# Routed rows gathered by token number instead of scattered, with norm, routing and shared expert interleaved, in a two-layer gated transformer on one Trainium2 core

### What does this kernel compute?

```python
n = layernorm(x)                                    # every token
scores = softmax(n @ gate_w.T)                      # 8 experts
top_vals, top_idx = top_k(scores, 2)                # two experts for each token
y = sum over its two e of top_val * (silu(n @ w1[e] + b1[e]) * (n @ w3[e] + b3[e])) @ w2[e] + b2[e]
z = silu(n @ sw1 + sb1) * (n @ sw3 + sb3) @ sw2 + sb2       # the shared expert, every token
x = x + tanh(g_ffn[0]) * (y + z)
```

### What was edited?

What it does, part by part:

- **No scatter.** `sorted_x`, the zeroing (memset, 17 DMAs of SP) and the 64 indirect DMAs are gone. SP stores each batch of normed tokens to DRAM in token order (`normed_x`, 16 DMAs of 256 KB). Before a tile is computed, POOL gathers its 128 rows by token number (`gather`): 72 indirect DMAs into `tile_x`, the first 6 ahead of the tiles, 9 after the fourth `choose`, then one a tile, 11 tiles ahead. SP's 12 loads of groups are gone.
- **Token numbers by one-hot products.** The list of token numbers and weights by slot is made by matmuls: for each of the 64 pairs of tile and choice, DVE compares (`hot`, 16 groups of 4 pairs) the slot's tile with 72 numbers and its row with 128 numbers, POOL multiplies the first by token number and weight (`tile_values`, 16 operations of 128 x 576), and PE accumulates 64 products of 128x128 by 144 columns into PSUM (`place`). DVE copies tokens and weights out (`tokens_of_tiles`). Padding slots get token 0 and weight 0. The output weight comes from there (`group_weights`, POOL).
- **Interleaving.** Norm, logits and shared expert are one loop: 8 passes with two batches of norm and one of shared each, then shared batches 7 to 15 with the routing and the one-hot steps spread between DVE's steps. The norm itself moves from DVE to ACT (`normed`: scale and shift; POOL makes the shift with 3 more small operations). Routing is done in two halves of 16 tiles, so Exp runs twice on ACT, each between Silu instructions.
- **Moved.** The first statistics go before the attention's last `normalise` but one on DVE; SP loads the small tensors, and POOL makes its constants, at the attention's end instead of after it. The 11 late weight chunks (load and split) start only after the last logits, since their buffers now hold the transposed norm; on POOL they stand ahead of `tile_values`. The matmuls of `ranks` are in float32 instead of the fast form.

The order on DVE after the passes, and the core of the rest:

```diff
         def mixture_on_sync(sp, m, load_context):
...
+            for b in range(BATCH):
+                part = slice(BT * b, BT * (b + 1))
+                sp.wait_ge(m.ln_done, b + 1)
+                sp.dma_start(normed_x[:, part, :], m.xn[:, part, :]).then_inc(m.normed_out[b // 4 > 0], 16)
...
+            sp.wait_ge(m.logits_ps, BATCH)
             load_late(Block(0, 0, 0), False, True)
...
-            sp.wait_ge(m.scattered, 16 * TILES)
         def mixture_on_gpsimd(pool, m):
...
+            for n in range(BATCH):
+                inverse_std(Block(n, n % 2, n // 2))
...
+            for n in range(LATE_CHUNKS):
                 split_late(Block(n, n % 2, n // 2))
...
+            def tile_values(g):
+                value = m.values.rearrange("p t s v -> p (t s) v")[:, 4 * g:4 * (g + 1)]
+                pool.wait_ge(m.rows_built, g + 1)
+                after(pool, m.placed_ps, 2 * (g - 1) if g > 1 else 0)
+                pool.tensor_tensor(m.tile_values[g % 2], m.tile_hot[g % RINGS].unsqueeze(2).broadcast_to([P, 4, 2, SORTED]),
+                                   value.unsqueeze(3).broadcast_to([P, 4, 2, SORTED]), ALU.mult).then_inc(m.tiles_built, 1)
...
+            pool.wait_ge(m.slots_done, 4)
...
+            for n in range(GROUP):
+                gather(n)
             pool.wait_ge(m.up_done, SHARED)
...
+            for n in range(SORTED):
+                if n % GROUP == 0:
+                    group_weights(n // GROUP)
+                choose(n)
+                if n == CHOICES - 1:
+                    for early in range(GROUP, PREFETCH):
+                        gather(early)
+                    for early in range(CHOICES):
+                        gather(PREFETCH + early)
+                elif n >= CHOICES and n + PREFETCH < SORTED:
+                    gather(n + PREFETCH)
         def mixture_on_scalar(act, m):
...
+            for i in range(PASSES):
+                norm_copied(nth(2 * i))
+                norm_copied(nth(2 * i + 1))
+                shared_rounded(nth(i))
+                if i < PASSES - 1:
+                    normed(nth(2 * i + 2))
+                    normed(nth(2 * i + 3))
+                if i == 5:
+                    exponential(0)
+                if i:
+                    shared(nth(i - 1))
...
         def mixture_on_vector(dve, m):
...
+            def hot(g):
+                tile, row = (f.rearrange("p t s -> p (t s)")[:, 4 * g:4 * (g + 1)] for f in (m.tile_f, m.row_f))
+                after(dve, m.tiles_built, g - RINGS + 1)
+                dve.tensor_tensor(m.tile_hot[g % RINGS], m.number.unsqueeze(1).broadcast_to([P, 4, SORTED]),
+                                  tile.unsqueeze(2).broadcast_to([P, 4, SORTED]), ALU.is_equal)
+                after(dve, m.placed_ps, 2 * (g - RINGS + 1) if g >= RINGS else 0)
+                dve.tensor_tensor(m.row_hot[g % RINGS], m.numbers[:, 0:P].unsqueeze(1).broadcast_to([P, 4, P]),
+                                  row.unsqueeze(2).broadcast_to([P, 4, P]), ALU.is_equal).then_inc(m.rows_built, 1)
...
+            for i in range(PASSES):
+                if i < PASSES - 1:
+                    mixture_stats(dve, m, nth(2 * i + 2))
+                    mixture_stats(dve, m, nth(2 * i + 3))
+                    mixture_aggregate(dve, m, nth(2 * i + 2))
+                    mixture_aggregate(dve, m, nth(2 * i + 3))
+                shared_residue(nth(i))
+                if i == 0:
+                    output_bias_parts()
...
+                if i > 0:
+                    shared_gate(nth(i - 1))
...
+                    shared_h_residue(nth(i - 1))
+                if i > 1:
+                    add(nth(i - 2))
+
+            shared_residue(nth(8))
+            less_top(1)
+            shared_gate(nth(7))
+            probabilities(1)
+            shared_h_residue(nth(7))
+            largest(0, 1, m.p)
+            add(nth(6))
+            second_largest(1)
+
+            shared_residue(nth(9))
+            shared_gate(nth(8))
+            tile_counts()
+            shared_h_residue(nth(8))
+            places()
+            add(nth(7))
+            place_of(0)
+
+            shared_residue(nth(10))
+            place_of(1)
+            rows_and_tiles()
+            shared_gate(nth(9))
...
+            token_values(0)
+            shared_h_residue(nth(9))
+            token_values(1)
+            add(nth(8))
+            hot(0)
+
+            shared_residue(nth(11))
+            shared_gate(nth(10))
+            hot(1)
+            shared_h_residue(nth(10))
+            hot(2)
+            hot(3)
+            add(nth(9))
+
+            for n in range(PLACED, BATCH - 1):
+                at_group = 3 * (n - PLACED) + RINGS
+                shared_residue(nth(n + 1))
+                shared_gate(nth(n))
+                hot(at_group)
+                shared_h_residue(nth(n))
+                hot(at_group + 1)
+                hot(at_group + 2)
+                add(nth(n - 1))
+            experts_ended()
+            tile_experts()
+            tokens_of_tiles()
+            shared_gate(nth(BATCH - 1))
...
         def mixture_on_tensor(pe, m):
...
+            for i in range(PASSES):
+                if i:
+                    norm_transposed(nth(2 * i))
+                norm_transposed(nth(2 * i + 1))
+                if i:
+                    shared_up(nth(i - 1))
+                else:
+                    shared_transposed(nth(0))
+                logits(nth(2 * i))
+                logits(nth(2 * i + 1))
...
+                if i > 1:
+                    shared_down(nth(i - 2))
+            for n in range(MIXED, BATCH):
+                shared_up(nth(n))
+                if n == MIXED + 1:
                     ranks()
+                if PLACED <= n < BATCH - 1:
+                    for t in range((n - PLACED) * TILES // 4, (n - PLACED + 1) * TILES // 4):
+                        place(t)
+                shared_down(nth(n - 1))
...
             paired_blocks(sp, BATCH, body, 0, 3)
-            clear(Block(BATCH, 0, BATCH // 2), SORTED - ZERO_TILES * BATCH)
             mixture_on_sync(sp, mix, load_context)
```

More of the change, by code:

```diff
@@ L47 @@
 GROUPS = SORTED // GROUP
-ZERO_TILES = SORTED // BATCH
 FFN_COLS = 2 * KC * HID
@@ new lines, in mixture_on_scalar, with normed, norm_copied @@
+        def mixture_on_scalar(act, m):
+            def normed(b):
+                act.wait_ge(m.ln_rstd, b.n + 1)
+                for t in range(BT):
+                    tile = BT * b.n + t
+                    last = act.activation(m.xn[:, tile, :], x[:, tile, :], ACT.Identity, bias=m.shift[b.z][:, t:t + 1],
+                                          scale=m.rstd[b.z][:, t:t + 1])
+                last.then_inc(m.ln_done, 1)
+            def norm_copied(b):
+                act.wait_ge(m.xt_ps, b.n + 1)
+                after(act, m.logits_ps, b.n - 1)
+                act.activation(m.normed_t[b.z], m.norm_bank[b.z], ACT.Copy).then_inc(m.x_round, 1)
+            act.wait_ge(a0.pv_ps, UNITS * BATCH)
+            normed(nth(0))
+            normed(nth(1))
@@ L1198, in shared_rounded, with exponential @@
+            def exponential(half):
+                part = slice(HALF * half, HALF * (half + 1))
+                act.wait_ge(m.logits_read, half + 1)
+                act.activation(m.p[:, part, :], m.p[:, part, :], ACT.Exp).then_inc(m.gate_exp, 1)
             def shared_rounded(b):
@@ L1358, in mixture_on_vector, with half_of @@
-            for s in range(2):
-                step(dve.tensor_tensor(m.rest, place, m.pick[s].bitcast(F32), ALU.mult))
-                step(dve.tensor_reduce(m.top[:, :, 0], m.rest, AX.X, ALU.add))
-                last = dve.tensor_copy(slots[:, :, s:s + 1], m.top[:])
-                if s == 0:
-                    step(last)
-            last.then_inc(m.slots_done, 1)
+            def half_of(half):
+                part = slice(HALF * half, HALF * (half + 1))
+                return part, m.top[:, part].broadcast_to([P, HALF, EXPERTS])
@@ L1474, in ranks, with place @@
                 both = m.both.rearrange("p t e -> p e t")
[L1475 to L1479 removed]
+                pe.wait_ge(m.slots_done, 1)
+                pe.matmul(m.rank_ps, m.earlier[:], both, start=True, stop=True)
+                pe.matmul(m.total_ps, ones[:], both, start=True, stop=True).then_inc(m.ranks_ps, 1)
+            def place(t):
+                g = t // 2
+                pe.wait_ge(m.tiles_built, g + 1)
+                for s in range(2):
+                    pair = 2 * (t % 2) + s
+                    last = pe.matmul(m.placed, m.row_hot[g % RINGS][:, pair, :], m.tile_values[g % 2][:, pair].rearrange("p v a -> p (v a)"), start=t + s == 0, stop=t == TILES - 1 and s == 1,
+                                     skip_group_check=True)
+                last.then_inc(m.placed_ps, 1)
             up_w = [m.chunk(k) for k in range(KC)]
```

432 lines of the change are left out of this document (220 added, 212 removed).

### What did one profiled run look like?

One profiled execution on the slowest core, in us unless ns is written; L12 is line 12 of the kernel. 1 busy time (PEld: TensorE's weight loads), 2 busy tenths in 40 slices (PEclk: granted clock), 3 DMA queues, 4 the chain that ended last, 5 costly groups with the idle time before them and its releaser, 6 DMA issues.

```text
span 1430.2 us, 27234 instructions
## 1 busy us (share of the span) xinstructions
PE 1226.3 (86%) x8692; PEld 1101.4 (77%) x8693; DVE 950.3 (66%) x2092; ACT 723.5 (51%) x1415; POOL 643.1 (45%) x727
## 2 busy tenths in 40 slices
PE   5999999796217999999956999999689999889998
PEld 4888888696117988888845888888578888778877
DVE  4788888688004533333345888888596877878886
ACT  3677777422002334444434777776334445556764
POOL 4334334175770011111146777752045554477776
PEclk9999999856558999999977999999799999989999
DMA  3232332221220032222333333330200000000000
GB/s 92 81 106 76 84 104 65 76 60 51 102 105 1 23 104 80 75 78 78 95 94 53 66 68 61 57 62 14 103 1 1 0 0 1 0 16 23 24 28 30
DMA packets 84196, 79.90 MB, mean 56 GB/s; under 512 B 26288, under 2 KB 76592, under 8 KB 83888
## 3 DMA queue, kind: packets, MB, share of 16 engines
q1 hardware_dynamic: 69808, 59.00, 14.5%
q0 software_dynamic: 11904, 16.82, 5.8%
q10 hardware_dynamic: 2432, 3.41, 0.8%
HBM read 42.42 MB, written 31.53 MB: 52 GB/s over the span
## 4 chain that ended last, share of the span: by engine, by line
PE 67%; DVE 11%; issue 7%; another core or an unknown queue 5%; ACT 4%; POOL 3%; DMA 2%; ACTq 0%; DVEq 0%; POOLq 0%
PE PSUM L665 11%; PE PSUM L667 10%; PE PSUM L666 10%; PE PSUM L737 6%; PE PSUM L716 5%; PE PSUM L725 4%; PE PSUM L680 2%; PE PSUM L735 2%; PE PSUM L2246 2%; PE PSUM L1455 2%; PE PSUM L2247 1%; PE PSUM L692 1%; PE PSUM L1534 1%; PE PSUM L2227 1%
## 5 line engine op out<-in xcount | busy, mean ns | idle before, releaser
L1180 POOL TENSOR_TENSOR s_m_x_hi<-s_m_bias,s_ones 128x128 fp32r<-128x128 f32 x72 | 28.8, 400 | 262.2 <-PE PSUM L1553 186.6
L1698 POOL TENSOR_TENSOR s_f_h_lo<-s_f_h,s_f_h_hi 128x512 fp32r<-128x512 f32 x64 | 87.2, 1372 | 109.2 <-ACT s_f_h_hi L1665 109.1
L737 PEld LDWEIGHTS PSUM<-s_a_v_diagonal,s_a_prob_t 128*128 128x128 f32 x1024 | 127.5, 194 | 0.0
L737 PE MATMUL PSUM<-s_a_v_diagonal,s_a_prob_t 128*128 128x36 f32 x1024 | 126.7, 270 | 0.0
L1418 DVE TENSOR_TENSOR s_m_h<-PSUM,s_m_h 128x256 f32<-128x256 f32 x72 | 30.6, 424 | 140.8 <-ACT s_m_h L1224 140.8
L862 POOL DMA_INDIRECT s_x<-sorted_y,s_slots x60 | 95.3, 1588 | 53.2 <-DMA s_x<-sorted_y,s_slots 37.1
L400 DVE TENSOR_REDUCE s_a_row_max<-PSUM 128x8 f32<-128x640 f32 x128 | 104.3, 815 | 14.0 <-PE PSUM L716 11.0
L407 DVE TENSOR_TENSOR s_a_less<-PSUM,s_a_row_max 128x640 f32<-128x640 f32 x128 | 104.8, 819 | 3.6 <-issue 0.2
L614 ACT ACTIVATE s_a_prob_t<-PSUM 128x640 f32<-128x640 f32 x128 | 89.5, 699 | 33.5 <-PE PSUM L725 31.2
L597 ACT ACTIVATE s_a_prob<-s_a_less 128x512 f32<-128x512 f32 x128 | 80.5, 629 | 44.3 <-DVE s_a_less L407 43.6
L716 PE MATMUL PSUM<-s_a_kd,s_a_q_hi 64*128 64x320 f32 x512 | 90.8, 360 | 13.6 <-DVE s_a_q_lo L370 12.8
(11 more groups left out here) (294 smaller groups left out, 4293.5 us busy)
## 6 DMA issues: line engine op xcount, KB each, us to landing
s_m_xn<-sorted_x SPq DMA_DIRECT2D x12, 771.0 KB, 5.5
sorted_y<-s_m_xn SPq DMA_DIRECT2D x11, 768.0 KB, 6.9
sorted_x<-s_zeros SPq DMA_DIRECT2D x16, 514.0 KB, 4.1
s_a_kd<-s_a_k_parts SPq DMA_DIRECT2D x256, 20.0 KB
s_x<-x SPq DMA_DIRECT2D x16, 256.0 KB, 3.5
s_a_ctx<-ctx SPq DMA_DIRECT2D x32, 128.0 KB
s_moe_raw<-moe_w SPq DMA_DIRECT2D x16, 256.0 KB
y<-s_x SPq DMA_DIRECT2D x16, 256.0 KB, 2.1
```

The source lines that it names most:

```text
L737: last = pe.matmul(a.o_ps[:, 2 * c:2 * c + 2, :], a.prob_t[j % 2][:, c, :], v[:, j // BT, 0, 2 * c:2 * c + 2], start=False, stop=c == PC - ...
L1698: pool.tensor_tensor(f.h_lo[m % 4][:], f.h[m % 4][:], f.h_hi[m % 4][:].bitcast(F32), ALU.subtract).then_inc(f.h_split, 1)
```

### What were the times without the change?

| | us |
|---|---|
| Median of 3 runs (lowest to highest) | 1432.34 (1431.34 to 1433.87) |
| The profiled execution's own time | 1431.9 |
| Its span, first to last instruction | 1430.2 |
| PE busy over the span | 1226.3 (86%) |
| DVE busy | 950.3 (66%) |
| ACT busy | 723.5 (51%) |
| POOL busy | 643.1 (45%) |

### What happened to the run time?

New time over old: 0.9727, so faster.

The changed kernel takes **1393.33 us** (median of 8 runs, 1392.01 to 1397.06) against 1432.82 for the kernel before (8 runs, 1431.34 to 1435.3): ratio 0.9727, 95% interval 0.9717 to 0.9738, 39.5 us won. Forecast were 1386 and a range of 1358 to 1416.

A forecast was written before the change was run, and what follows sets the result against it. Scatters were taken to bound layer 0's mixture stage. Terms 74.3 + 34.1 + 39.5 + 11.3 = 159.2 us, plus 12 for collisions, put the first tile 45.9 earlier: 1431.9 - 45.9 = 1386 us, range 1358 to 1416.

The forecast's parts named there:

- twice: Layer 0's mixture: expert tiles wait for the scatters, and the other engines hardly get on beside them; PE lost 65.7 us.
- Passes: Eight passes of norm, logits and shared expert from the attention's end: 74.3 us, regular ones 9.7 by a loop through engines.
- Routing batches: Four shared batches with routing after the passes, bound by DVE: 34.1 us, plus six for collisions.
- One-hot batches: Batches after the routing, PE's products waiting for one-hot groups behind the same batch's gate: 39.5 us, plus collisions.
- Collisions: DVE and POOL both on SBUF in the new stage: 0.5 us per meeting operation, 12 us taken, bounds 0 and 25.
- Tail: From the one-hot batches to the first tile: down, addition, small steps, copies and POOL's third gather, 11.3 us.
- The tiles unchanged, 0 for the nine gathers: Expert tiles stay at 3.0 us each; nine gathers after the fourth `choose` cost 0, with 11 us as bound.
- the first rival: In the tiles, gathers hold PE back as scatters did: 72 gathers cost 74 us, so 1460; 6 in 100.
- The rival that gathers hold PE back as scatters did: In the tiles, each gather costs PE 1.03 us, 74 us for 72, so 1460; 6 in 100.
- The clock stays low: In the passes PE stays at 1.2 GHz: 38 us more there, about 6 in later batches, 1430; 6 in 100.
- The change misses: The 81 us of nearly idle engines are not the scatters' doing and stay: about 1440; 3 in 100.
- SP's loads and the zeroing: SP's stores and the dropped zeroing beside PE-bound work: 0; a us or two if zeroing held the attention.

The follow-up runs named there:

- e1: The kernel before without its 64 scatters and the waits for them, the expert tiles working on zeroed rows: 1354.4 us.
- e8: The changed kernel with PE's place products of batches 11 to 14 issued behind the down product of the batch before: 1387.7 us.
- e10: The changed kernel with six gathers back to back behind the fourth choice instead of nine, the other three one a tile later: 1388.9 us.
- e3: The changed kernel with 32 more gathers in the tile loop, one at every second tile, into an unread part of the buffer: 1395.6 us.
- e6: The kernel before with 64 gathers, three in flight, in place of the 64 scatters, the expert tiles working on zeroed rows: 1432.0 us.
- e5: The kernel before with one more POOL operation (128x512) behind each of the 64 scatters: 1438.1 us.

### Why the prediction came out as it did

- **What bounded the kernel** was read rightly: the scatters bound the stage. Its price was read too low: 65.7 us in the windows, where e1's stage is 75.8 shorter and its time 78.4. The 65.7 are PE's idle time alone; the 56 matmuls that ran in the stall took 15.29 us too, and at the later 0.124 each would have taken 6.9, so 74 of the 81 us were lost. That the stage was bound "twice" is half wrong: the last scatter is issued at 427.20, and the first tile's transposes at 499.70 stand right behind PE's last shared product, with no idle time before them, so the tiles' wait for the scatters cost nothing. Of e1's 75.8 us the new code ahead of the tiles takes 33.3 back (a stage of 174.6 against 141.3). What interleaving and gathers are worth each, no run separates.
- **Passes**, forecast 74.3: measured 73.8 (290.0 to 363.75). Within them pass 0 took 5.2 (7.6), pass 1 11.9 (9.0), the four regular ones 9.4 to 9.7 (9.7), pass 5 13.4 (13.5); that the sum fits to 0.5 us is in part luck, as the first two terms were 2.4 too long and 2.9 too short. The loop statistics, POOL, ACT's norm, Silu, gate, addition fits DVE's 4.3 us wait for Silu in it.
- **Routing batches**, forecast 34.1 + 6 of collisions: 42.1 (363.75 to 405.9).
- **One-hot batches**, 39.5 + 6: 45.4 to the last place product (405.9 to 451.33). The rule behind it, PE waiting for `tile_values`, holds; but e8 shows that PE's order cost some 4 us of it and of the tail, which I had not seen: down stood behind place, and the addition waited 6.2 us.
- **Collisions**, 12 taken, 25 the bound: DVE's groups of 363 to 460 (below; total, mean ns of one) run 10.5 us over their undisturbed 0.68, 0.445 and 0.69 each, the routing steps some 7 more by the timeline; at most 14 of it lies on the path (42.1 - 34.1 and 45.4 - 39.5). The single size was off: 0.95 for a one-hot step that meets `tile_values` (1.63 against 0.68), not 0.5, on fewer steps. The Trainium skill's page SBUF — State Buffer, section SBUF: two separate sides, that I had weighed as a whole operation lost, fits these rows better than the one pair I went by; not every step met one, so the sum stayed under its bound.

```profile
L1435 DVE TENSOR_TENSOR s_m_xn<-s_m_numbers,s_m_xn 128x512 f32<-128x512 f32 x16 | 14.7, 918 | 0.0
L1432 DVE TENSOR_TENSOR s_m_xn<-s_m_numbers,s_m_xn 128x288 f32<-128x288 f32 x16 | 11.4, 714 | 0.0
L1472 DVE TENSOR_TENSOR s_m_h_lo<-s_m_h,s_m_h_hi 128x512 fp32r<-128x512 f32 x9 | 8.6, 953 | 0.8 <-ACT s_m_h_hi L1259 0.7
```

- **Tail**, 11.3: 13.2 (451.33 to 464.57), as down of 13, behind PE's waits, ran at 0.21 us a matmul at first and took 2.8 in place of 1.7, and the gather 5.8 in place of 5.3.
- Together 174.6 for 171.2: 3.4 long.
- **The tiles unchanged, 0 for the nine gathers**: this step failed. The bound of 11 was for `choose` coming late; it didn't come late. What happened is the mechanism of the first rival, in one place: nine transfers in a row hold back ACT, DVE and PE, and 4.7 us go. The clock of the first tiles, 0.80 in 465 to 482, is not the loss, as e10 has 0.83 in its first 17 us. By issuing six in a row e10 wins 4.4 us.
- **The rival that gathers hold PE back as scatters did** was turned down by the layer-1 gathers, and at the tiles' spacing rightly so (e3). But the reason given for that rival is right: e6 shows that gathers do just that when they stand close. What saved the forecast is not that a gather differs from a scatter, but that there is one each 3 us. By e6, 64 of them issued in a row ahead of the tiles would have brought the stall back.
- **The clock stays low**: 0.88 in the passes, so no. **The change misses**: e1 excludes it.
- **SP's loads and the zeroing**, 0, "a us or two" if it did help: without the zeroing the attention ends no earlier (282.9 to 284.2 in the other profiles, 282.6 before); -1.3 behind the tiles, not told apart further.

The miss of 7 us is then 3.4 in the stage and 4.7 in the tiles, less 1.3.

**Open** is the path. In the stall most instructions of PE come by themselves, weight load and matmul (behind its first microseconds only two rows of matmuls, 18 from 371.02 and 4 from 396.81, stand close), though PE went on at full rate for some 10 us after the first scatter at 346.31, as a row of PE in the kernel before shows, 0.12 behind the one ahead of it:

```profile
356.40 0.28 PE L666 MATMUL PSUM<-s_moe_w,s_m_h_lo 128*128 128x256 f32 x1
356.51 0.28 PE L667 MATMUL PSUM<-s_moe_w,s_m_h_hi 128*128 128x256 f32 x1
```

That looks like an instruction supply that runs dry and then comes in drops. The Trainium skill's page Runtime: NRT & Kernel Launch, section Instruction fetch mechanics, has each engine's sequencer fetch the next block of instructions by DMA while it executes the current one, and calls the cost of crossing into a block mostly hidden. The trace speaks against a late fetch. Its DMA view counts the fetches by queue (packets, MB, share): first e1, 357 to 425, where PE is at full rate; then the kernel before, 354 to 356 and 445 to 447.

```profile
q8 instruction: 5, 0.08, 0.5%
```

```profile
q8 instruction: 1, 0.02, 4.3%
...
q8 instruction: 1, 0.02, 2.7%
```

Between these two, in 356 to 445, the kernel before has no fetch on q8. I take q8 for PE's queue, as its blocks come at PE's pace: one in some 15 us of e1 at full rate, and none while PE nearly stands. Then PE ran the instructions of the stall one by one from a block that had been fetched ahead of it. The DMA engines were only 0.26 busy, so it isn't their bandwidth either. What held the instructions back is not shown.

### What carries over to other kernels?

Here an indirect transfer of 128 rows cost POOL about 1.3 us, and 64 in a row held up the instructions of all the others. With 1.05 us of POOL's work between them, or one in each turn of a loop, the others kept their pace. That alone wins nothing if the next stage waits for the last transfer: e5's spaced scatters took 1438.1 in all. When work is interleaved by hand, look at what stands behind each wait on the in-order engines (down behind place, experts behind the last group): a handful of such moves and a shorter row of gathers were worth another 12 us, and half of POOL's splits on an idle ACT 3.4 more. Idle time alone understates a stall's price when the work done in it is slow too: 65.7 us idle, 74 by the count of matmuls, 75.8 with the cause taken out.

### What did the runs show of the hardware that was not expected?

- In the stall PE's instructions start on a grid of 0.70 us: in e6 matmuls at 426.53 and 429.33 (four steps), weight load and matmul 1.40 apart, and from 433.53 one transpose each 0.70, 7.6 us after POOL began its last gather at 425.95.
- Gathers into SBUF and scatters to DRAM, rows of 1024 and of 1028 bytes, do the same harm: 1432.0, 1431.0 and 1432.8.
- DVE's steps with PSUM operands (L1461 0.75, L1466 0.88 for two, beside POOL and without it) show no collision with POOL; a step on 128x8 in SBUF alone waited 1 us for POOL's operation to end.
